# Causal attention stage: an earlier fill, and other half quarters for the next heads' projections, rotary steps and copies

## The edit

- No engine waits for all cleared buffers at the start. The first user of each of the filled parts waits in its place (`scores` and `split_maximum` and `maximum_row` of head 0, group 0).
- Head 0 is projected into banks 2 to 5 in turn. Every other head uses bank 5, and bank 4 for its sixth pair of tiles.
- The projections of head h+2 move from slots 8 to 13, 15 and 16 to slots 9 to 15, with two in slot 13. The second waits for no bank of its neighbour.
- ScalarE's copy of the high halves of the queries (q_hm) moves from right behind the copy out of PSUM (slots 11 and 12) to slots 14 and 18. The squares move from 18 and 19 to 16 and 17, and `high` from 9 to 11 to 8 to 10.
- On VectorE the cosines move from 18 and 19 to 16 and 17, the sums of squares from 0 and 1 to 18 and 19, `rotate` from 3 and 5 to 1 and 3, `scale` from 8 and 9 to 5 and 8, `low` from 10 and 12 to 9 and 11.
- On GpSimd the four sine products move from 18, 19, 0 and 1 to 16 to 19, and the inverse roots from slot 3 to slot 0.

```diff
@@ -149,7 +149,7 @@
     TURN_MAX = {18: (1, 0), 0: (0, 1), 3: (0, 2), 9: (0, 3)}
     DENOMINATOR = {2: (-1, 3), 6: (0, 0), 8: (0, 1), 14: (0, 2)}
     OUTPUT = {4: (-1, 3), 7: (0, 0), 10: (0, 1), 16: (0, 2)}
-    PROJECT = {8: 0, 9: 1, 10: 2, 11: 3, 12: 4, 13: 5, 15: 6, 16: 7}
+    PROJECT = {9: (0,), 10: (1,), 11: (2,), 12: (3,), 13: (4, 5), 14: (6,), 15: (7,)}
     TURN = {11: 0, 12: 1, 13: 2, 15: 3, 17: 4, 19: 5}
     TURNED_COLS = (("q_hl", 0, 0), ("q_hl", 1, 0), ("k_hh", 0, 3 * HD), ("k_hh", 1, 3 * HD), ("k_lm", 0, 2 * HD), ("k_lm", 1, 2 * HD))
 
@@ -204,6 +204,10 @@
 
             return 0 if (g, kt) == (0, 1) else max(0, kt - QG * g)
 
+        def made_bank(h, n):
+
+            return MX + n % 4 if h == 0 else PB - (n == 5)
+
         block = ctx.enter_context(nc.Block())
         if loads:
             load_ahead(nc, block, loaded, loads)
@@ -219,6 +223,8 @@
                     pe.wait_ge(qm_out, 2 * h + 1 + g // 2)
                     if g == 0:
                         pe.wait_ge(turn_out, 6 * h + 5)
+                    if h == g == 0:
+                        pe.wait_ge(cleared, CLEARED)
                 if (g, kt) == (2, 8):
                     pe.wait_ge(turn_out, 6 * h + 6)
                 wait(pe, probs_ready, s - 1)
@@ -252,9 +258,9 @@
                 if j in (0, 8):
                     pe.wait_ge(turn_out, 6 * h + (3 if j == 0 else 4))
                 wait(pe, m_taken, NT * h + (0, 0, 0, 1, 4, 5, 5, 6)[j] if j < 8 else NT * h + j)
-                if j == 6:
-                    pe.wait_ge(raw_out, NT // 2 * min(h + 2, HEADS))
-                    pe.wait_ge(V_out, NT // 2 * min(h + 2, HEADS))
+                if j in (2, 6) and is_head(h + 1):
+                    pe.wait_ge(raw_out, NT // 2 * (h + 1) + j + (4 if j == 2 else 2))
+                    pe.wait_ge(V_out, NT // 2 * (h + 1) + j + (4 if j == 2 else 2))
                 for c in range(j // CHUNK + 1):
                     tiles = min(CHUNK, j + 1 - CHUNK * c)
                     bank = ps[:, MX + MAX_BANK[j] + c, :]
@@ -309,11 +315,12 @@
 
                 if n == 0:
                     wait(pe, m_taken, NT * (h - 1))
-                wait(pe, raw_out, NT // 2 * h + n)
-                wait(pe, V_out, NT // 2 * h + n)
+                free = NT // 2 * h + (n - 3 if h == 0 else n - (n == 5))
+                wait(pe, raw_out, free)
+                wait(pe, V_out, free)
                 for a in range(2):
                     t = 2 * n + a
-                    mm = nc.tensor.matmul(ps[:, PB, a * 3 * HD:(a + 1) * 3 * HD], xnT[:, t * P:(t + 1) * P], WT[:, 0:3, h, :], start=True, stop=True)
+                    mm = nc.tensor.matmul(ps[:, made_bank(h, n), a * 3 * HD:(a + 1) * 3 * HD], xnT[:, t * P:(t + 1) * P], WT[:, 0:3, h, :], start=True, stop=True)
                 mm.then_inc(projected, 1)
 
             def turn(h, n):
@@ -348,14 +355,14 @@
                 ahead, tiles = MAXIMA.get(slot, (0, ()))
                 if tiles and is_head(h + ahead):
                     for_maximum(h + ahead, tiles[0])
-                if slot in PROJECT and is_head(h + 2):
-                    project(h + 2, PROJECT[slot])
+                if is_head(h + 2):
+                    for n in PROJECT.get(slot, ()):
+                        project(h + 2, n)
                 if slot in TURN and is_head(h + 1):
                     turn(h + 1, TURN[slot])
                 if len(tiles) > 1 and is_head(h + ahead):
                     for_maximum(h + ahead, tiles[1])
 
-            pe.wait_ge(cleared, CLEARED)
             for h in range(-2, HEADS + 1):
                 for q in range(NQ):
                     if is_head(h):
@@ -386,7 +393,7 @@
             def projected_out(h, n):
 
                 act.wait_ge(projected, NT // 2 * h + n + 1)
-                bank = ps[:, PB, 0:6 * HD].rearrange("p (t a e) -> p t a e", a=3, e=HD)
+                bank = ps[:, made_bank(h, n), 0:6 * HD].rearrange("p (t a e) -> p t a e", a=3, e=HD)
                 if n == 0:
                     wait(act, cos_ready, 2 * h)
                     wait(act, sin_ready, 4 * h)
@@ -417,16 +424,22 @@
                 bank, cols = ps[:, XB, :].bitcast(F16), slice(half * T // 2, (half + 1) * T // 2)
                 if what == "q_hl":
                     nc.scalar.activation(q_hl[h % 2][:, cols], bank, ACT.Copy).then_inc(turn_out, 1)
-                    act.wait_ge(turn_out, 6 * h + n + 1)
-                    nc.scalar.activation(q_hm[h % 2][0:HD, cols], q_hl[h % 2][0:HD, cols], ACT.Copy).then_inc(qm_out, 1)
                 elif what == "k_hh":
                     nc.scalar.activation(k_hh[h % 2][:, cols], bank, ACT.Copy).then_inc(turn_out, 1)
                 else:
                     nc.scalar.activation(k_lm[h % 2][0:HD, cols], bank[0:HD], ACT.Copy).then_inc(turn_out, 1)
 
+            def high_queries(h, half):
+
+                cols = slice(half * T // 2, (half + 1) * T // 2)
+                act.wait_ge(turn_out, 6 * h + half + 1)
+                nc.scalar.activation(q_hm[h % 2][0:HD, cols], q_hl[h % 2][0:HD, cols], ACT.Copy).then_inc(qm_out, 1)
+
             def maximum_row(h, g):
 
                 act.wait_ge(m2_turned, GROUPS * h + g + 1)
+                if h == g == 0:
+                    act.wait_ge(cleared, CLEARED)
                 nc.scalar.activation(q_hm[h % 2][HD:HD + 2, g * QW:(g + 1) * QW], ps[:, XB, :].bitcast(F16)[HD:HD + 2, 0:QW], ACT.Copy)\
                     .then_inc(m2_out, 1)
 
@@ -441,16 +454,18 @@
 
                 if slot in TURN_MAX and is_head(h + TURN_MAX[slot][0]):
                     maximum_row(h + TURN_MAX[slot][0], TURN_MAX[slot][1])
-                if slot in PROJECT and is_head(h + 2):
-                    projected_out(h + 2, PROJECT[slot])
+                if is_head(h + 2):
+                    for n in PROJECT.get(slot, ()):
+                        projected_out(h + 2, n)
                 if slot in TURN and is_head(h + 1):
                     turned_out(h + 1, TURN[slot])
-                if slot in (18, 19) and is_head(h + 2):
-                    squares(h + 2, slot - 18)
-                if slot in (9, 10, 11) and is_head(h + 1):
-                    high(h + 1, slot - 9)
-
-            act.wait_ge(cleared, CLEARED)
+                if slot in (16, 17) and is_head(h + 2):
+                    squares(h + 2, slot - 16)
+                if slot in (8, 9, 10) and is_head(h + 1):
+                    high(h + 1, slot - 8)
+                if slot in (14, 18) and is_head(h + 1):
+                    high_queries(h + 1, slot // 18)
+
             for h in range(-2, HEADS + 1):
                 for q in range(NQ):
                     if is_head(h):
@@ -479,6 +494,8 @@
                 u, mine = GROUPS * h + g, slice(QG * g, QG * g + QG)
                 dve.wait_ge(m_taken, NT * h + QG * g + QG)
                 wait(dve, m2_turned, u - GROUPS + 1)
+                if h == g == 0:
+                    dve.wait_ge(cleared, CLEARED)
                 nc.vector.tensor_tensor(m2[:, mine, 0], negm[:, mine], unit[:].to_broadcast([P, QG]), ALU.mult).then_inc(m_hi, 1)
                 dve.wait_ge(m_hi, u + 1)
                 nc.vector.scalar_tensor_tensor(out=m2[:, mine, 1], in0=negm[:, mine], scalar=1 / M_UNIT, in1=m2[:, mine, 0],
@@ -553,19 +570,19 @@
                         maximum(h + ahead, j)
                         if j % QG == QG - 1:
                             split_maximum(h + ahead, j // QG)
-                if slot in (18, 19) and is_head(h + 2):
-                    cosines(h + 2, slot - 18)
+                if is_head(h + 2):
+                    if slot in (16, 17):
+                        cosines(h + 2, slot - 16)
+                    if slot in (18, 19):
+                        square_sums(h + 2, slot - 18)
                 if is_head(h + 1):
-                    if slot in (0, 1):
-                        square_sums(h + 1, slot)
-                    if slot in (3, 5):
-                        rotate(h + 1, (slot - 3) // 2)
-                    if slot in (8, 9):
-                        scale(h + 1, slot - 8)
-                    if slot in (10, 12):
-                        low(h + 1, (slot - 10) // 2)
-
-            dve.wait_ge(cleared, CLEARED)
+                    if slot in (1, 3):
+                        rotate(h + 1, slot // 2)
+                    if slot in (5, 8):
+                        scale(h + 1, slot // 8)
+                    if slot in (9, 11):
+                        low(h + 1, slot // 10)
+
             for h in range(-2, HEADS + 1):
                 for slot in range(2 * NQ):
                     half_quarter(h, slot)
@@ -607,11 +624,9 @@
                     for kt in (QG * r + 2 * (slot % 2), QG * r + 2 * (slot % 2) + 1):
                         if kt > 0:
                             add(h, g, kt)
-                if slot in (18, 19) and is_head(h + 2):
-                    sines(h + 2, 0, slot - 18)
-                if slot in (0, 1) and is_head(h + 1):
```

(5 more changed lines are left out.)

## The program it belongs to

```python
x = x + _L0_attn_ref(_layernorm(x, axis=-1), wqkv, wo, q_norm_w, k_norm_w)
...
qkv = jnp.einsum('btc,oc->bto', x, wqkv)
q, k, v = jnp.split(qkv, 3, axis=-1)
...
q = _rmsnorm(q, q_norm_w)
k = _rmsnorm(k, k_norm_w)
...
q = _rope(q, cos, sin)
k = _rope(k, cos, sin)
scale = D ** (-0.5)
attn = jnp.einsum('bhtd,bhsd->bhts', q, k) * scale
causal = jnp.tril(jnp.ones((T, T), dtype=bool))
attn = jnp.where(causal, attn, -jnp.inf)
attn = jax.nn.softmax(attn.astype(jnp.float32), axis=-1).astype(q.dtype)
out = jnp.einsum('bhts,bhsd->bhtd', attn, v)
out = out.transpose(0, 2, 1, 3).reshape(B, T, H * D)
return jnp.einsum('bte,ce->btc', out, wo)
```

## Baseline

| what | value |
|---|---|
| kernel, median of 3 runs | 3303.52 us (3302.53 to 3304.41) |
| the profiled execution | 3306.72 us, its span 3304.9 us |
| first instruction of the causal stage's GpSimd part | 36.53 us |
| first projection | 47.83 us |
| first scores | 105.50 us |
| from one head to the next | 65.76 us (the turn before `for_maximum` 7 starts at 431.97 and at 497.73 us) |
| busy from 300 to 400 us, of 100 us | PE 90.72, DVE 76.56, ACT 57.04, POOL 87.66 |
| busy from 400 to 500 us, of 100 us | PE 90.30, DVE 59.96, ACT 63.08, POOL 80.13 |

### Profiler output for the unedited kernel

How to read it: one execution, slowest core, us unless ns; L and a number is a source line. 1 busy time by engine, 2 the same in 40 slices (tenths; PEclk the granted TensorE clock), 3 DMA queues, 4 the chain that set the end, 5 groups by cost and what they waited for, 6 DMA issues and landing times. The chain is left out here.

```text
span 3304.9 us, 51316 instructions
## 1 busy us (share of the span) xinstructions
PE 2899.5 (88%) x17872; PEld 1386.3 (42%) x17872; DVE 2303.1 (70%) x3149; ACT 1757.6 (53%) x3590; POOL 2085.0 (63%) x1563
## 2 busy tenths in 40 slices
PE   3899989998999847777777999999999999999698
PEld 2444444444444425444442333333333333333466
DVE  3677667765777457647746777777777777777577
ACT  2565656566656436536623555555555555555487
POOL 3588878888888735425614666666666666666331
PEclk7999999999999969888887999999999999999799
DMA  3000000000000031011100000000000000000000
GB/s 84 1 1 1 1 1 1 1 1 1 1 1 1 1 62 25 20 30 25 26 16 1 1 1 1 1 1 1 1 1 1 1 1 1 1 1 1 20 20 25
DMA packets 45809, 31.52 MB, mean 10 GB/s; under 512 B 24654, under 2 KB 38528, under 8 KB 45568
## 3 DMA queue, kind: packets, MB, share of 16 engines
q1 hardware_dynamic: 45568, 28.43, 3.8%
HBM read 17.94 MB, written 1.05 MB: 6 GB/s over the span
## 5 line engine op out<-in xcount | busy, mean ns | idle before, releaser
L1556 POOL TENSOR_TENSOR at_acc_pool<-at_acc_pool,at_pT 128x512 f32<-128x512 f32 x576 | 771.5, 1339 | 381.0 <-ACT at_pT L1429 360.2
L1429 ACT ACTIVATE at_pT<-ps 128x512 f32<-128x512 f32 x1024 | 556.2, 595 | 448.3 <-PE ps L1347 448.3
L601 POOL TENSOR_TENSOR at_acc<-at_acc,at_pT 128x512 f32<-128x512 f32 (+3 forms) x512 | 624.7, 1220 | 172.6 <-ACT at_pT L384 115.0
L1461 DVE TENSOR_REDUCE at_negm<-ps 128x1 f32<-128x2048 f32 x256 | 586.8, 2292 | 138.0 <-PE ps L1328 134.0
L1356 PE MATMUL ps<-at_pT,V 128*64 128x512 f32 x2048 | 495.9, 605 | 0.7 <-ACT at_pT L1429 0.7
L384 ACT ACTIVATE at_pT<-ps 128x512 f32<-128x512 f32 (+3 forms) x640 | 306.6, 532 | 272.7 <-PE ps L228 183.6
L475 DVE TENSOR_REDUCE at_negm<-ps 128x1 f32<-128x128 f32 (+15 forms) x256 | 325.9, 1283 | 116.0 <-PE ps L263 116.0
L1346 PE MATMUL ps<-at_q_hh,k_hl 128*128 128x512 f16 x1024 | 392.3, 383 | 0.6 <-ACT at_pT L1429 0.6
L1347 PE MATMUL ps<-at_q_ml,k_uh 128*128 128x512 f16 x1024 | 389.0, 380 | 0.0
L246 PE MATMUL ps<-at_pT,at_V 128*64 128x512 f32 (+3 forms) x1280 | 289.3, 556 | 0.6 <-ACT at_pT L384 0.6
L227 PE MATMUL ps<-at_q_hl,at_k_hh 128*128 128x512 f16 (+3 forms) x640 | 225.3, 352 | 31.9 <-ACT at_pT L384 31.8
(11 more groups left out here) (245 smaller groups left out, 5681.6 us busy)
## 6 DMA issues: line engine op xcount, KB each, us to landing
loc_vs<-loc_v SPq DMA_DIRECT2D x64, 128.0 KB, 2.3
moe_w<-L_ffn_w SPq DMA_DIRECT2D x16, 256.0 KB, 3.1
loc_wqkv<-L_ffn_wqkv SPq DMA_DIRECT2D x3, 768.0 KB, 5.1
wo<-L_attn_wo SPq DMA_DIRECT2D x2, 512.0 KB, 9.2
wq<-L_attn_Wq SPq DMA_DIRECT2D x2, 512.0 KB, 5.5
WoD<-L_attn_Wo SPq DMA_DIRECT2D x2, 512.0 KB, 6.0
out<-x SPq DMA_DIRECT2D x4, 256.0 KB, 2.3
loc_h<-xf SPq DMA_DIRECT2D x8, 127.0 KB
```

The source lines that it names most:

```text
L601: pool.tensor_tensor(mine[:, cols], first[:, cols], pT[(s + kt) % RING][:, cols], ALU.add).then_inc(added, 1)
L1429: nc.scalar.activation(pT[kt % RING][:], ps[:, ST + kt % 2, :], ACT.Exp).then_inc(probs_ready, 1)
L1461: nc.vector.tensor_reduce(negm[u % 2][:, m:m + 1], ps[:, MX:MX + 4, :].rearrange("p b n -> p (b n)"), AX_X, ALU.max, negate=True).then_inc ...
L1556: pool.tensor_tensor(mine[:], first[:], pT[b][:], ALU.add).then_inc(added["pool"], 1)
```

## Forecast, written ahead of the run

The prediction took a chain of single steps to bound the fill and TensorE the 16 steady heads. From 3303.5 us it took 14 and 13 us, giving 3276.5, forecast as 3277 us, range 3257 to 3293.

## On the chip

The kernel now needs 1.2% less time.

The changed kernel takes 3263.94 us (median of 4 runs, 3261.55 to 3265.8) where the kernel before took 3303.97 us in the same measurement. The ratio is 0.9878, with a 95% interval of 0.986 to 0.9895: 40 us less. The profiled spans are 3304.9 and 3264.0 us, 40.9 us apart, and the last output products of the causal stage start at 1155.91 and 1115.35 us, 40.6 us apart. So all of the gain lies in the causal stage.

What follows compares the result with a forecast made beforehand.

Steps and rivals of the forecast that it cites:

- the fill: At the stage's start: no wait for memsets, four banks for the projections, sines about 17 us earlier; 14 us net.
- the two terms: Time saved at the causal stage's start, 14 us, and in its 16 steady heads, 13 us.
- Some was to be given back: At the stage's start: ScalarE copies head 1's first projections after `high`, so the first turn comes about 3 us later.
- The two waits that were to go in a steady head: TensorE's 1.20 us before the first projection goes; its 1.35 us for exponentials in slot 13 mostly goes.
- The sum: Whole kernel: 3303.5 us less 14 us at the start and 13 us in 16 steady heads gives 3276.5 us.
- what VectorE takes back: Steady head: the fifth maximum's wait grows about 0.9 us; some 0.8 us appears behind slots 16 to 19.
- The crowding of slots 16 to 19: Steady head: VectorE gets about 15 us of work there, as long as the slots last; some 0.8 us wait behind.
- The way to slower: Slots 16 to 19 make TensorE wait 2 us more a head, 32 us, ending at 3308 us; slower by over 0.2%: 0.06.
- The net of a head: Each steady head: waits removed less waits added on TensorE, 0.8 us saved, 13 us for 16 heads.

## Looking back

### Why the prediction was right in direction and short by a third

Forecast were 3277 us and a gain of 26.5 us, 14 us of it in the fill and 13 us in the heads; measured were 3263.94 us and 40 us, inside the range of 3257 to 3293 us. Without the clock dips the two terms came out at 16.1 us and 13.4 us, the second by luck, as two errors cancelled. Most of what was missing, 11.0 us, are seven clock dips fewer.

The main cause of the 40 us, as measured: the earlier fill gives 19.9 us alone (3283.71 us), and the new slots give 19.5 us alone (3284.09 us). Within the slots, the one move that carries the gain is that of ScalarE's two query copies out of slots 11 and 12: made alone it gave 44.5 us (3259.14 us), and undone in the changed kernel it cost 22.4 us (3286.31 us). The moved projections are worth 8 to 10 us (3273.65 us without them). The moved rotary steps (cosines, sums of squares and what follows on them, on three engines) cost 31.7 us: with them put back the kernel took 3232.24 us. With them moved, VectorE took the ninth maximum 2.43 us after TensorE had started its scores, instead of 0.74 us, and TensorE then waited for the maxima behind it. Two things made VectorE late there: a cosine stood ahead of that maximum, and three small steps took 1.1 to 1.2 us instead of 0.17 us, each until an instruction of GpSimd ended. These amounts depend on each other and do not add up to one sum.

- *The fill, 14 us forecast, 16.1 measured.* The start at about 36.5 us and the sines right behind GpSimd's memsets (which fill the constant parts) came as forecast (36.86 and 48.51 us, 18.1 us earlier; 17 had been forecast). The projections were faster than forecast: 5.44 us for all eight, because TensorE's clock was still at 2.4 GHz (granted share 0.95 from 36 to 47.8 us, against 0.60 before, where the engine had idled 13.45 us and then ran at 1.2 GHz). At 1.62 us each, as in the kernel before, they would have ended at about 50 us (an estimate, 36.86 + 8 x 1.62); so the clock brought the last 1.5 us, down to the end of the memsets at 48.4 us. Some was to be given back because ScalarE copies head 1's first projections only behind `high`, 3 us in the forecast; that is real: the first copy of halves came 20.3 us earlier (61.05 instead of 81.37 us), the first turn only 18.0 us (66.45 instead of 84.43 us), 2.3 us less. First scores came at 85.45 us with the fill alone, at 85.75 us with fill, projections and query copies moved, and at 89.40 us with the rotary steps moved too; with those moved but the projections back it was 87.26 us. So the last 3.7 us need the moved rotary steps, and 2.1 us of them the moved projections as well. The Trainium skill (Perfetto Trace Analysis, "Matmuls") says that independent groups of matmuls should go through different PSUM banks, so that emptying one overlaps with filling the next. The trace agrees in the mechanism: with one bank TensorE stood 0.73 to 0.80 us ahead of each projection, with four it ran through all eight (5.44 us; part of that is the clock). But here it was worth little: with one bank at 2.4 GHz a projection would have taken 0.89 + 0.73 us, as the first of head 1 does in the changed kernel, and the last would again have ended at about 50 us (an estimate), 1.5 us behind the memsets.
- *The two waits that were to go in a steady head, 1.20 us ahead of the first projection and 1.35 us for exponentials in slot 13, went as forecast.* The query copies were worth more than their visible waits: moved alone they shortened the head from 65.76 to 63.66 us, 2.1 us, while the waits that the profile lists for them are 1.6 us. The other 0.5 us lie in pauses between matmuls that the list does not show; between the starts of the same matmuls they do show: the stretch from the projection in slot 12 to the denominator in slot 14 took 8.66 us before (476.01 to 484.67) and 6.57 us then (395.30 to 401.87).
- *The step that failed by leaving something out: the clock.* The sum took 65.76 us for every head and held no term for the clock. Every second head was 67.3 us, with TensorE at 1.2 GHz for 3.4 us behind slots 12 to 14. The mean clock of 0.98 stood in the row that the forecast used, and was read over. With the query copies alone moved no steady head had such a dip. Eight dips of about 1.57 us make 12.6 us, of which the change won seven, 11.0 us. This is most of the 13.5 us by which the forecast fell short.
- *The term that was mis-sized: what VectorE takes back.* Counted were 0.9 us at the fifth maximum and 0.8 us in the slots behind. Measured were 0.7 us more at the fifth (1.62 for 0.92), and 2.4 us a head for the moved rotary steps (65.08 us with them, 62.70 us without). The crowding of slots 16 to 19 was seen, but priced as one overflow and not as a delay handed on at each maximum in turn, and the small steps that wait for GpSimd were not seen. The way to slower that the prediction named, 2 us a head more than counted in these slots, came out at 1.6 us more; it did not show in the total because the query copies and the clock gave more than was counted.
- *The net of a head* was then forecast at 0.8 us and came out at 0.68 us (13.4 us for all heads without the dips, 8.8 us of them in the 13 steady ones), from two errors that cancel: a larger gain at ScalarE, a larger loss at VectorE. That is luck and no support for either size.

What stays open: why the clock fell in every second head of the kernel before, though the heads between have the same three waits of 0.24, 1.35 and 0.78 us; why it fell in one head only of the changed one, behind a wait of 1.62 us that all its heads have; and why in the changed kernel with the copies put back, whose heads are longer than the changed one's, it did not fall in steady heads at all. Open too is how the cost of the rotary steps divides between their order on VectorE and their meeting with GpSimd.

### What to carry to other kernels

In a loop where every engine walks the same slots in order, ask of each side step which waiting engine stands behind it in its own queue: here a copy of 1.06 us that nobody needed before the next head held back the exponentials, and moving it alone won 44.5 us. Work that feeds the next round belongs behind the item on which the busiest engine waits: the rotary steps, of 1.2 us each on VectorE, moved two slots earlier in among the maxima, cost 2.4 us a head. When a move puts VectorE's steps beside others of GpSimd, look at the durations of the small ones as well as at the waits. When several moves come in one change, measure them one at a time, since a net gain can hide a part that loses 32 us.

### What the runs showed of the hardware that was not expected

- Idle time can cost TensorE twice. In the kernel before, every second head had 3.4 us at half the clock behind three waits of 2.37 us in all, and was 1.57 us longer. With ScalarE's query copies moved alone (63.66 us a head), which takes two of the three waits away, there was no dip in any steady head.
- The same does not follow for each such cluster. The heads between the long ones had the same 2.37 us of waits and no dip, and 1.65 us of waits in the same slots, in the changed kernel with the copies put back, brought no dip in a steady head either. The one dip of the changed kernel came behind a wait of 1.62 us that every head of it has.
- TensorE was at 2.4 GHz for the first projections after 1.72 us of idle time (the next four matmuls of this kind took 0.89 us), and at 1.2 GHz for the same matmuls (1.62 us for four) after 13.45 us.
- A small step of VectorE can take as long as what GpSimd is doing. In the changed kernel steps of 128x4 and 128x16 elements that began inside a sine product or a sum of GpSimd ended 0.02 to 0.07 us after it (55 of 55 from 300 to 900 us), up to 1.19 us instead of 0.17 us; those that began with GpSimd idle or inside its inverse roots took 0.17 us (37 of 37).
